# A graph network's fused attention stage: ScalarE's queries' copy and VectorE's node masks change places in their engines' order

## What was changed

In ScalarE's step the copy of the next group's queries (`q_sb`) out of PSUM moves from ahead of the two pairs of Relu and Exp to behind them, just ahead of the copy of the keys; the copy of the priorities (`pri_e`) stays ahead. In VectorE's step the node masks of the next group (`nodes_masked(*after)`) move ahead of the head products of the group before (`heads_masked(*before)`). TensorE's order is untouched, and no instruction is added or dropped.

```diff
--- before.py
+++ after.py
@@ -1743,10 +1743,10 @@
                             shares(*before)
                         if here:
                             edges_masked(*here, 2, ETYPES)
+                        if after:
+                            nodes_masked(*after)
                         if before:
                             heads_masked(*before)
-                        if after:
-                            nodes_masked(*after)
                         if here:
                             product(*here)
                         if new:
@@ -1814,11 +1814,8 @@
                                 .then_inc(ystd_ok, 1)
                         A.preload_act_table(ACT.Exp)
                         if after:
-                            par = after[1]
                             take(act, pri_ok)
-                            A.activation(pri_e[par][:], ps_p[:], ACT.Copy).then_inc(pri_copied, 1)
-                            take(act, q_ok)
-                            A.activation(q_sb[par][:], ps_q[:], ACT.Copy).then_inc(q_copied, 1)
+                            A.activation(pri_e[after[1]][:], ps_p[:], ACT.Copy).then_inc(pri_copied, 1)
                         if here:
                             take(act, gap_ok)
                             below = ch.mark(A.activation(grow[:], gap[:], ACT.Relu))
@@ -1828,6 +1825,8 @@
                             ch.until(above)
                             A.activation(fade[:], fade[:], ACT.Exp, scale=-1.0).then_inc(ex_ok, 1)
                         if after:
+                            take(act, q_ok)
+                            A.activation(q_sb[after[1]][:], ps_q[:], ACT.Copy).then_inc(q_copied, 1)
                             take(act, k_ok)
                             A.activation(kT[0][:], ps_k[:], ACT.Copy).then_inc(k_copied, 1)
 
```

## What the kernel has to compute

```python
def _L1_gnn_ref(x, ntype, etype, src, dst, W_kqv, W_a, rel_pri, rel_att):
    ...
    kqv = typed_linear(x, ntype, W_kqv).reshape(n, H, D)      # one weight per node type (3)
    k_e = kqv[src]
    q_e = kqv[dst]
    v_e = kqv[src]
    kw = edge_typed(k_e, etype, rel_att)                      # one weight per edge type (4)
    a = (kw * q_e).sum(-1) * rel_pri.T[etype] / jnp.sqrt(jnp.float32(D))
    m = edge_typed(v_e, etype, rel_att)
    amax = jax.ops.segment_max(a, dst, num_segments=n)
    ex = jnp.exp(a - amax[dst])
    esum = jax.ops.segment_sum(ex, dst, num_segments=n)
    attn = ex / esum[dst]
    h = jax.ops.segment_sum(m * attn[..., None], dst, num_segments=n)
    h = h.reshape(n, H * D)
    h = typed_linear(h, ntype, W_a)
    h = jax.nn.relu(h)
    return h
```

## Where the time went without the edit

| | before |
|---|---|
| time, median of 3 runs | 5580.07 us (5574.4 to 5580.73) |
| the profiled execution: time, span | 5586.38 us, 5584.7 us |
| mean granted TensorE clock | 0.844 |
| fused stage: first to last start of the scan in L1682 (50 groups) | 2971.7 to 4039.7 us, 21.8 us a group |
| busy of 250 us, from 3500 to 3750: PE, DVE, ACT, POOL | 204.97, 201.25, 151.51, 93.25 us |
| granted TensorE clock, DMA share in that stretch | 0.89, 0.39 |

### One profiled run, no edit

The page is one execution under the profiler, slowest core; times in us unless marked ns, Lnnn a source line. Parts: engine busy times, 40 slices in busy tenths (PEclk is TensorE's granted clock), DMA queues, the critical chain, the costliest instruction groups (busy, mean ns, idle before and its releaser), DMA issues. The chain is left out here.

```text
span 5584.7 us, 70078 instructions
## 1 busy us (share of the span) xinstructions
PE 2764.2 (49%) x12793; PEld 1787.2 (32%) x12793; DVE 3626.3 (65%) x13358; ACT 2224.2 (40%) x4741; POOL 3174.6 (57%) x3076
## 2 busy tenths in 40 slices
PE   0000000177787876555537888888722277771111
PEld 0000000044455554333324444444422255551111
DVE  6767655366787886555546887888756577773343
ACT  0000000055565664333325666666555466661111
POOL 5666437555554554777764333433145467766776
PEclk9999999999999998777768898888855599995555
DMA  4565130022466887666644433434345456653332
GB/s 71 100 126 101 9 9 3 19 78 76 136 168 148 161 160 137 121 123 118 120 86 105 106 104 99 106 102 106 71 112 143 126 165 169 171 161 83 87 92 75
DMA packets 944538, 593.81 MB, mean 106 GB/s; under 512 B 195727, under 2 KB 864053, under 8 KB 944424
## 3 DMA queue, kind: packets, MB, share of 16 engines
q1 hardware_dynamic: 624778, 429.98, 26.8%
q0 software_dynamic: 118400, 109.99, 13.3%
q10 hardware_dynamic: 201296, 53.20, 6.2%
HBM read 416.97 MB, written 264.73 MB: 122 GB/s over the span
## 5 line engine op out<-in xcount | busy, mean ns | idle before, releaser
L1559 POOL DMA_INDIRECT b_rows<-node_ext,b_stage x400 | 409.8, 1025 | 641.8 <-POOLq L78 518.0
L1221 POOL DMA_INDIRECT h_rows<-e_rows,h_stage x400 | 408.7, 1022 | 245.4 <-issue 108.4
L344 PE MATMUL ps_dh<-dxT,w1s 128*128 128x512 f32 x784 | 450.5, 704 | 88.7 <-PEq L78 88.6
L353 PE MATMUL ps_do<-w2s,dh 128*128 128x128 f32 x3136 | 406.2, 283 | 0.0
L1237 POOL DMA_INDIRECT node_ext<-h_outr,h_stage_add x200 | 319.6, 1598 | 133.0 <-POOLq L78 81.8
L353 PEld LDWEIGHTS ps_do<-w2s,dh 128*128 128x128 f32 x3136 | 368.7, 193 | 48.0 <-issue 48.0
L331 ACT ACTIVATE dh<-ps_dh,b1s 128x512 f32<-128x512 f32 x392 | 268.2, 686 | 198.1 <-ACTq L78 197.4
L1475 POOL DMA_INDIRECT m_xs<-x_rows,m_stage x200 | 199.1, 995 | 258.8 <-POOLq L78 213.4
L320 ACT ACTIVATE dn<-dx,db,dr 128x128 f32<-128x128 f32 x784 | 322.4, 481 | 22.9 <-ACTq L78 22.3
L545 POOL DMA_INDIRECT rec_src<-rb_moved,rb_stage x200 | 198.4, 992 | 192.9 <-POOLq L78 135.1
L1221 POOL DMA_INDIRECT h_rows<-node_ext,h_stage x200 | 199.4, 997 | 158.7 <-POOLq L78 94.9
(11 more groups left out here) (401 smaller groups left out, 9087.6 us busy)
## 6 DMA issues: line engine op xcount, KB each, us to landing
dx<-in_x SPq DMA_DIRECT2D x196, 256.0 KB
out<-dy SPq DMA_DIRECT2D x196, 256.0 KB, 2.1
node_ext<-in_x ACTq DMA_DIRECT2D x50, 1000.0 KB, 8.4
e_rows<-h_outr SPq DMA_DIRECT2D x100, 256.0 KB
h_keep<-keep_src SPq DMA_DIRECT2D x150, 128.0 KB
h_e1r<-e_rows SPq DMA_DIRECT2D x50, 256.0 KB, 4.5
h_e2r<-e_rows SPq DMA_DIRECT2D x50, 256.0 KB, 5.4
src_x<-b_normal SPq DMA_DIRECT2D x50, 256.0 KB
```

The costliest lines, as they stand in the source:

```text
L344: nc.tensor.matmul(ps_dh[c][:], w1s[:, c * D:(c + 1) * D], dxT[s][:], start=True, stop=True)\
L353: last = nc.tensor.matmul(ps_do[:, j * P:(j + 1) * P], dh[s][:, c, j * P:(j + 1) * P], w2s[:, c, :], start=False, stop=(j == TG - 1 and c ...
L1221: gp.indirect_dma_start(rows[s][:, j, :], None, table, bass.IndirectOffsetOnAxis(ap=stage[s][:, j:j + 1], axis=0), bounds_check=bound, oob ...
L1559: gp.indirect_dma_start(rows[par][:, k, j, :], None, node_ext[0:N], bass.IndirectOffsetOnAxis(ap=stage[par][:, k, j:j + 1], axis=0), bound ...
```

## Expected

The prediction took a loop of dependences through VectorE, TensorE and ScalarE to set the fused stage's pace, with no engine full. Its sum was 5580 - 56.6 + 5 - 12 = about 5517 us, range 5485 to 5543.

## Measured

The kernel now needs 1.1% less time.

| | before | after |
|---|---|---|
| time, median of 4 runs | 5579.59 us (5574.4 to 5580.73) | 5512.99 us (5508.78 to 5522.43) |
| ratio to before, 95% interval | | 0.9885 (0.9868 to 0.9902) |
| span of the profiled execution | 5584.7 us | 5507.1 us |
| fused stage, first to last start of the logits' scan | 2971.7 to 4039.7: 1068.0 us | 2960.0 to 3963.1: 1003.1 us |
| a group (49 steps) | 21.80 us | 20.47 us |

The change made the kernel 66.6 us faster, and the stage accounts for 1068.0 - 1003.1 = 64.9 us of that. The two profiled spans differ by 11 us more than the medians; that much lies ahead of the stage (2971.7 - 2960.0), where no instruction was changed.

The account below looks back on a forecast made before the run.

Parts of the forecast that it names:

- The term for the exponentials: Fused stage: VectorE's wait before the weighted product in 47 groups, 56.6 us in all, goes whole: -56.6 us.
- The term for the swap on VectorE: Fused stage: head masks come some 2.2 us later, TensorE may wait 0.25 us in about 20 groups: +5 us.
- The term for the clock: TensorE's key product: with about 1.1 us less idle ahead, ten groups change to short form, 1.24 us each: -12 us.
- The way to the other side: TensorE, waiting for head masks, drops its clock in 50 groups, losing over 1.5 us each: about 5600 us; slower 0.04.

## Afterwards

### Why the prediction was right

**The main cause, shown.** The kernel got faster because ScalarE no longer held back the exponentials behind a copy that waited for TensorE. VectorE's wait before the weighted product, which needs both exponentials, fell from 60.4 to 2.1 us over the stage. With ScalarE's reordering alone the kernel took 0.9837 of the time before (0.9823 to 0.985); with VectorE's reordering alone it took 1.0001 (0.9991 to 1.001).

**The term for the exponentials: right.** The prediction took the whole wait of 56.6 us out, because VectorE's statistics would still be running when the exponentials ended. In the group read from the trace after, the exponentials end at 3515.97, VectorE is busy to 3516.16, and over the stage 58.3 us went.

**The term for the swap on VectorE: too small.** VectorE's swap puts the node masks ahead of the head products, and so the head masks, for which TensorE's head product waits, come later. The prediction put it at +5 us: the idle time ahead of the head products would return as other waits, which the swap alone bore out (42.1 us left, 44.1 came back), and the later head masks would hold TensorE by 0.25 us in 20 groups. With the swap alone TensorE stood for them in 3 groups only, 0.5 us in all, and the ratio of 1.0001 shows no loss; that the stage was 5.0 us longer in that trace bears out the +5 only by chance. Next to ScalarE's part the swap costs 1003.1 - 980.7 = 22.4 us. What was mis-sized is the short key product ahead of the head product: the prediction took 4.42 us for it, as before, but it takes 3.60 us in 24 of 50 groups of the changed kernel. The head masks come no earlier for that, so TensorE stands 0.93 us in 23 groups, 21.3 us in all. The logits, which wait for the head product in TensorE's order, come late: VectorE's wait before them rose from 23.6 to 41.0 us.

**The term for the clock: right in direction, too small.** The prediction said that with less TensorE idle time ahead of the key product some groups would change from 5.66 to 4.42 us, and gave -12 us, ten groups at 1.24 us. TensorE's idle time ahead of the shares (the four-column products of the segment sums, a few steps before the key product) did fall, from 1.52 to 0.27 us. But the two lengths came from one pair of groups; before, key products ran from 4.42 to 6.08 us, with 8 of 50 at 4.42. With ScalarE's part alone the stage is 87.3 us shorter, of which the wait before the weighted product is 58.3. The other 29.0 us are about what TensorE's turns of the inverse sums and key products lost in length, 312.5 - 284.1 = 28.4 us over 50 groups, while the granted clock went from 0.89 to 0.92. That the clock follows idle time ahead of these products was tested: two added products (1.54 us a group) in TensorE's gap between the shares and the turn brought the granted clock of the stage from 0.92 to 1.00, 48 of 50 key products to 3.60 us and the stage from 1003.1 to 965.5 us. The Trainium skill, "TensorE: Matmul & The Clock Gate", section "What's actually happening", says that "the default state is throttled, and activity releases the throttle". The trace agrees: with the added activity the granted clock went from 0.92 to 1.00.

**The sum held because two errors nearly cancel, which is luck.** Forecast were about 5517 us, measured 5512.99. Forecast in the stage: -56.6 + 5 - 12 = -63.6 us. Measured: -58.3 + 22.4 - 29.0 = -64.9 us. The 22.4 and 29.0 are differences of stage lengths, so this sum has to close; beside them stand the 21.3 us that TensorE waited for head masks and the 28.4 us of shorter turns and key products. The way to the other side, in which TensorE would wait for the head masks and drop its clock, came about by half: it does wait, but the granted clock of the stage rose from 0.89 to 0.92.

**What stays open.** That the 29.0 us are the clock's rests on their size and on the test with added products, which filled another gap than the one that ScalarE's part shortened. ScalarE's part together with the filled gap was not run.

### What to carry to other kernels

In a loop of engines, put the step that closes the loop ahead of steps with slack in each engine's order, and look in the trace for an engine that waits for one partner while the input of its next, critical step is already there: ScalarE began the exponentials' steps 1.4 us after their input was there (3541.91 against 3540.52), and VectorE lost 1.2 us a group. Moving an engine's work into its idle time gains nothing if the step behind it waits for another engine anyway: with VectorE's reordering alone 42.1 us left one wait and 44.1 came back in others. Judge two reorderings apart, since one that made no measurable difference alone (ratio 1.0001) cost 22.4 us beside the other, once TensorE was faster.

### What the runs showed of the hardware

A program can be faster for having more work: two more products of 384 columns in the gap, 1.54 us a group, brought TensorE's granted clock to 1.00 in the stage and took 37.6 us off it. Without them TensorE stood idle 1.9 to 2.5 us ahead of the turn of the inverse sums (L1438), behind 1.03 us of products of four columns, the granted clock of the stage was 0.92, a mean of the two levels (1.2 and 2.4 GHz), and the key product took 5.78 us in every second group against 3.60 us in the others.
